# A graph layer's opening stage rearranged: row runs of nodes in five groups, normalised in place, with the next stage's weights, lists and first inputs loaded beside it

## The chip, the core and the metric

One core of a Trainium2 chip runs the whole kernel. Its engines work side by side, each through its own list of instructions: PE (matmuls; PEld is its weight load), DVE (vector), ACT (scalar functions), POOL (GpSimd) and SP, which here only issues DMA transfers. Engines wait for each other on semaphores. The metric is the device time of one execution in microseconds (us); lower is better.

## The reference

A graph layer followed by a mixture of experts, on 6250 nodes of 256 features and 100000 edges sorted by destination. Cut to what matters here:

```python
def graph_layer(h, src, dst, rbf, W1, b1, W2, b2, U1, c1, U2, c2):
    gate = sigmoid(silu(rbf @ W1 + b1) @ W2 + b2)        # per edge
    aggr = segment_sum(gate * h[src], dst, num_segments=6250)
    return h + (silu(concatenate([h, aggr], -1) @ U1 + c1) @ U2 + c2)

x = x + graph_layer(layernorm(x), src, dst, edge_attr, ...)
x = x + experts(layernorm(x))                            # top 2 of 8 experts
```

The change concerns `layernorm(x)` (the stage that writes the normalised rows to memory, where the edges gather them) and what has to be ready before the first edge can be worked on.

## The kernel before

The kernel runs four stages one after the other: `normalise`, `edges`, `nodes`, `experts`. Each stage is an `nc.Block()` in which every engine has its own hand-written program, and a barrier of all engines stands between two stages. What sets the order around the change is therefore the order in which each engine's program is written, and its waits.

**normalise** holds the padded 6272 rows in 49 tiles of 128 nodes. Seven groups (`NG`) of seven tiles (`GT`) are loaded by SP; partition p of tile t in group g holds node g·896 + t·128 + p, so each partition's part of a load is seven separate rows of 1 KB. Per group DVE computes mean and variance (`statistics`: seven BN_STATS at L195, seven BN_AGGR at L198, one TENSOR_SCALAR at L200), ACT takes the root (L141), DVE makes reciprocal root and shift (`scales`: L72 to L76 and L208, six short instructions), ACT writes the normalised tiles into one of three buffers `hout` (seven ACTIVATEs, L150) and issues their store into `scaled_h` itself (L156). DVE works two groups ahead of ACT.

Beside that, POOL writes a table of node numbers (`node`, an IOTA of 128x6336, L119) and zeroes the sums (`aggr`, a MEMSET of 128x12672, L121). DVE opens with `spans`: from the destination lists (`rows`, 98x1024) it finds for each of the 196 superblocks of 512 edges the first node and the number of 64-node windows (L171 to L176). That goes to memory and back onto one partition (POOL, L124 and L126), DVE makes the table of windows from it (`window_table`, L180 to L190, ahead of the last group's scales), and POOL stores the table to `seg_table` (L128).

**edges** begins after the barrier with SP loading ten sets of constants: source list, both copies of w1, w2, b1, three copies of b2, destination list, table, and the table broadcast to 128 partitions (`starts`, L297 to L306), then the first two pairs of edge inputs (L312, L313). POOL zeroes `b2parts`, fills `one`, waits for the source list, and issues gathers, four per superblock (L332), into four buffers: the gathers of superblock k wait for the message of k-4. DVE waits for all ten constants (semaphore `consts_in`), splits the weights and bias (L224, L225, L414 to L416), and subtracts each superblock's first node from the destinations (L417). Only then come the per-superblock steps: ACT rounds the inputs (L373), DVE takes the remainder (L426), PE runs the first layer (L539, L540), ACT the silu, PE the second layer, ACT the tanh (L360), DVE multiplies by the gathered rows (the message, L439).

```python
            dve.wait_ge(consts_in, 16 * NCONST)
            split_weight(nc.vector, chain, w1hi[:], w1lo[:], w1f[:])
            ...
            for k in range(NS):
                u = k % 4
                if k >= 4:
                    pool.wait_ge(msg_done, k - 3)
```

## Time and profile before

| What | Value |
|---|---|
| Median of three runs | 1796.6 us (1793.2 to 1800.2) |
| Profiled execution | 1794.84 us; its span in the trace 1793.1 us |
| PE, DVE, ACT, POOL busy over the span | 88%, 73%, 59%, 60% |
| Mean granted clock of TensorE | 0.954 of full speed |
| Instructions | 35812 |

The span is what the trace covers, from its first to its last instruction; the execution's own time has another 1.7 us around it. Busy shares are means over stages that have different limits, so what a change in the first stage is worth has to be read from the rows of that stage. In the rows further down, times are microseconds from the start of the span, a name such as `edge_p` is a tile's name behind its stage's name, and what stands in square brackets is the idle time of the engine before the instruction and what ended it.

### The profile page before, as it was taken

The page shows a single profiled execution, that of the slowest core. Times are in us where ns is not written, and L with a number is a line of the kernel's source. Part 1 is how long each engine was busy: PE and PEld are TensorE (multiplying, and loading weights), DVE is VectorE, ACT ScalarE, POOL GpSimd, SP SyncE. Part 2 cuts the span into 40 slices and gives each one's busy share as a digit, 9 for nine tenths or more (in the row PEclk, how much of TensorE's full clock was granted, in tenths as well). Part 3 has the DMA queues.
Part 4 walks back from the last instruction along what each step waited for, and adds up shares of the span by engine and source line. Part 5 has one row for each costly group of instructions (what it writes and reads, how often), then busy time and mean ns, then how long its engine had stood idle before and what let it go on. Part 6 is the DMA issues. An engine that isn't in the chain of part 4 may idle for free. (4 is left out here: it accounts for less than half of the span.)

```text
span 1793.1 us, 35812 instructions
## 1 busy us (share of the span) xinstructions
PE 1570.9 (88%) x11528; PEld 1316.4 (73%) x11529; DVE 1311.8 (73%) x2331; ACT 1055.1 (59%) x1413; POOL 1083.0 (60%) x1023
## 2 busy tenths in 40 slices
PE   0299999999999999999999994999820999999896
PEld 0288888888888888888888882666620889888785
DVE  8388888888888888888888882567643666675664
ACT  4388888888888888888888871232200334433332
POOL 4377777777777777777777750055552355454454
PEclk9999999999999999999999996999955999999998
DMA  7665665656556566565665644244223355655554
GB/s 234 180 160 150 155 157 149 161 151 156 155 150 162 150 156 155 150 162 149 158 154 151 160 109 144 83 146 165 87 98 131 83 107 85 127 103 93 99 114 64
DMA packets 136025, 246.71 MB, mean 138 GB/s; under 512 B 21636, under 2 KB 92679, under 8 KB 135978
## 3 DMA queue, kind: packets, MB, share of 16 engines
q0 software_dynamic: 59136, 131.08, 30.5%
q1 hardware_dynamic: 63912, 100.26, 21.2%
q10 hardware_dynamic: 12932, 14.85, 2.6%
q8 instruction: 19, 0.31, 0.1%
q14 instruction: 26, 0.21, 0.0%
HBM read 200.74 MB, written 45.36 MB: 137 GB/s over the span
## 5 line engine op out<-in xcount | busy, mean ns | idle before, releaser
L332 POOL DMA_INDIRECT edge_ghs<-scaled_h,edge_src x784 | 759.7, 969 | 246.9 <-issue 238.2
L560 PE MATMUL edge_p<-edge_w2f,edge_hid 128*128 128x256 f32 x1568 | 354.6, 379 | 0.0
L560 PEld LDWEIGHTS edge_p<-edge_w2f,edge_hid 128*128 128x128 f32 x1568 | 298.2, 190 | 49.6 <-issue 0.3
L1189 POOL DMA_INDIRECT out<-exp_y,exp_index x116 | 194.8, 1679 | 226.3 <-DVE exp_y L1296 192.2
L439 DVE SCALAR_TENSOR_TENSOR edge_p<-edge_p,edge_ghs 128x1024 f32<-128x1024 f32 x196 | 241.5, 1232 | 114.5 <-ACT edge_p L360 114.5
L360 ACT ACTIVATE edge_p<-edge_p 128x1024 f32<-128x1024 f32 x196 | 197.6, 1008 | 173.7 <-PE edge_p L564 105.1
L446 DVE TENSOR_TENSOR edge_mlo<-edge_p,edge_mhi 128x1024 f16<-128x1024 f32 x196 | 239.0, 1219 | 12.2 <-ACT edge_mhi L366 11.9
L539 PE MATMUL edge_p<-edge_xs,edge_w1hi 128*128 128x512 f32 x392 | 171.5, 438 | 77.6 <-DVE edge_xs L426 76.2
L562 PE MATMUL edge_p<-edge_w2hi,edge_hhi 128*128 128x256 f32 x784 | 238.7, 305 | 0.0
L564 PE MATMUL edge_p<-edge_w2hi,edge_hlo 128*128 128x256 f32 x784 | 220.8, 282 | 0.0
L563 PE MATMUL edge_p<-edge_w2lo,edge_hhi 128*128 128x256 f32 x784 | 220.1, 281 | 0.0
L366 ACT ACTIVATE edge_mhi<-edge_p 128x1024 f16<-128x1024 f32 x196 | 200.0, 1021 | 3.1 <-DVE aggr L466 3.1
L1225 ACT ACTIVATE exp_g<-exp_p,exp_b1c 128x512 f32<-128x512 f32 x116 | 79.9, 689 | 189.5 <-PE exp_p L1367 189.5
L562 PEld LDWEIGHTS edge_p<-edge_w2hi,edge_hhi 128*128 128x128 f32 x784 | 148.5, 189 | 11.4
L540 PE MATMUL edge_p<-edge_xs,edge_w1lo 128*128 128x512 f32 x392 | 156.6, 399 | 0.0
L563 PEld LDWEIGHTS edge_p<-edge_w2lo,edge_hhi 128*128 128x128 f32 x784 | 148.3, 189 | 2.5
L564 PEld LDWEIGHTS edge_p<-edge_w2hi,edge_hlo 128*128 128x128 f32 x784 | 147.7, 188 | 0.0
L1379 PE MATMUL exp_p<-exp_w2hi,exp_ghi 128*128 128x256 f32 x464 | 131.5, 283 | 13.0 <-DVE exp_glo L1326 13.0
L750 POOL DMA_INDIRECT lists<-node_f,node_ia x49 | 52.9, 1079 | 148.4 <-DVE node_ib L1018 135.6
L426 DVE TENSOR_TENSOR edge_xs<-edge_x,edge_xs 64x512 fp32r<-64x512 f32 x196 | 135.0, 689 | 9.5 <-ACT edge_xs L373 3.4
L539 PEld LDWEIGHTS edge_p<-edge_xs,edge_w1hi 128*128 128x128 f32 x392 | 74.7, 191 | 86.1 <-DVE edge_dstf L417 75.8
L373 ACT ACTIVATE edge_xs<-edge_x 128x512 fp32r<-128x512 f32 x196 | 121.8, 622 | 17.1 <-DMA edge_x<-in_rbf 17.1
(198 smaller groups left out, 3362.2 us busy)
## 6 DMA issues: line engine op xcount, KB each, us to landing
edge_x<-in_rbf SPq DMA_DIRECT2D x196, 256.0 KB
exp_rows<-lists SPq DMA_DIRECT2D x30, 520.0 KB, 4.2
edge_ghs<-scaled_h,edge_src POOLq DMA_INDIRECT x784, 2.8
norm_x<-in_x SPq DMA_DIRECT2D x7, 896.0 KB, 11.2
scaled_h<-norm_h ACTq DMA_DIRECT2D x7, 896.0 KB, 4.0
node_x<-in_x SPq DMA_DIRECT2D x7, 896.0 KB, 5.5
node_h<-scaled_h SPq DMA_DIRECT2D x7, 896.0 KB, 9.9
out<-node_x SPq DMA_DIRECT2D x7, 896.0 KB, 4.3
```

The costliest lines, as they stand in the source:

```text
L332: nc.gpsimd.indirect_dma_start(out=ghs[u][:, t, :], out_offset=None, in_=scaled_h, in_offset=bass.IndirectOffsetOnAxis(ap=src[:, column:co ...
L360: nc.scalar.activation(p2[u][:], p2[u][:], ACT.Tanh, scale=0.5).then_inc(tanh_done, 1)
L366: nc.scalar.activation(mhi[u][:], p2[u % 2][:].rearrange("p t d -> p (t d)"), ACT.Copy).then_inc(mhi_done, 1)
L439: nc.vector.scalar_tensor_tensor(out=p2[u % 2][:], in0=p2[u % 2][:], scalar=1.0, in1=ghs[u][:], op0=ALU.add, op1=ALU.mult).then_inc(msg_do ...
L446: nc.vector.tensor_tensor(mlo[u][:], p2[u % 2][:].rearrange("p t d -> p (t d)"), mhi[u][:], ALU.subtract).then_inc(mlo_done, 1)
L539: mm(p1[:, c, :], w1hi[:, cols], xs[u % 2][:], start=True, stop=False)
L540: last = mm(p1[:, c, :], w1lo[:, cols], xs[u % 2][:], start=False, stop=True)
L560: last = mm(out, hid[:, c, edge], w2f[:, c, :], start=False, stop=end)
L562: mm(out, hhi[:, c, edge], w2hi[:, c, :], start=False, stop=False)
L563: mm(out, hhi[:, c, edge], w2lo[:, c, :], start=False, stop=False)
L564: last = mm(out, hlo[:, c, edge], w2hi[:, c, :], start=False, stop=end)
L1189: nc.gpsimd.indirect_dma_start(out=out, out_offset=bass.IndirectOffsetOnAxis(ap=index[:, t:t + 1], axis=0), in_=y[:, t, :], in_offset=None ...
```

## The change

**normalise.** The 49 tiles become five groups of 7, 12, 12, 12 and 6 (`PARTS`). Partition p now holds nodes 49p to 49p+48, so a group is one run of 6 to 12 KB per partition. ACT writes the normalised values over the inputs, the `hout` buffers go, and SP issues the stores, each when its group is ready. The minus one half of the Newton step moves into the variance (and is undone by `scale=-2.0` in the root), which makes `scales` five instructions long. POOL zeroes `aggr` first, then `b2parts`, fills `one`, sends the spans to memory, and writes `node` after that. ACT issues the loads of weights, biases and both lists at its start. SP loads the first group of rows, the destination rows, the other groups, and the first two pairs of edge inputs.

**Behind the last group** DVE makes the table (`segment_table`, now kept in the chip's memory, no store) and then does what opened `edges`: the splits and the subtraction (`edge_parts`). The broadcast of first nodes to 128 partitions is a matmul of ones with one row instead of a load from memory.

**edges** has no constants to load or prepare; its tiles come in as `keep` (`EdgeTiles`). The per-superblock steps are as before, and so are `nodes` and `experts`.

`scaled_h` holds row n of node n in both versions, so what the edges gather is the same; only which partition works on a node differs.

POOL's list, from the end of the program's own constants to its first gathers; before (`[waits ...]` are the semaphores an instruction waits for):

```order
L119 IOTA node 128x6336
L121 MEMSET aggr 128x12672
L124 DMA seg_scratch<-norm_span_i 98x2x2 [waits norm_span_ready,norm_start_made]
L126 DMA norm_flat<-seg_scratch 1x14x28 [waits norm_span_out]
L128 DMA seg_table<-norm_table 16x1x49 [waits norm_table_ready]
L80 UNCONDITIONAL_BRANCH [waits norm_table_out]
L321 UNCONDITIONAL_BRANCH [waits barrier_Pool_Activation_PE_DVE_SP_gather]
L323 MEMSET edge_b2parts 128x256
L324 MEMSET edge_one 128x128
```

and after:

```order
L157 MEMSET aggr 128x12672
L158 MEMSET edge_b2parts 128x256
L159 MEMSET edge_one 128x128
L161 DMA seg_scratch<-norm_span_i 98x2x2 [waits norm_span_ready]
L162 ISA
L162 IOTA node 128x6336
L165 DMA norm_flat<-seg_scratch 1x14x28 [waits norm_span_out]
L106 UNCONDITIONAL_BRANCH [waits norm_start_made,norm_flat_in]
L368 UNCONDITIONAL_BRANCH [waits barrier_Pool_Activation_PE_DVE_SP_gather]
L376 DMA edge_ghs<-scaled_h,edge_src 128x256 x16
```

The IOTA has moved from ahead of the long MEMSET to behind the sending of the spans, which DVE makes; two MEMSETs have moved across the barrier, and the store of the table is gone.

DVE's list at the barrier between the two stages (the two branches are the end of one stage and the start of the next); before:

```order
L76 TENSOR_TENSOR norm_rstd<-norm_rstd,norm_std 128x7 [waits norm_vector_step]
L208 SCALAR_TENSOR_TENSOR norm_shift<-norm_mean_var,norm_rstd 128x7 [waits norm_vector_step]
L80 UNCONDITIONAL_BRANCH
L398 UNCONDITIONAL_BRANCH [waits barrier_Pool_Activation_PE_DVE_SP_release]
L224 CAST edge_w1hi<-edge_w1f 128x256 [waits edge_consts_in]
L225 TENSOR_TENSOR edge_w1lo<-edge_w1f,edge_w1hi 128x256 [waits edge_prep]
L224 CAST edge_w2hi<-edge_w2f 128x512 [waits edge_prep]
L225 TENSOR_TENSOR edge_w2lo<-edge_w2f,edge_w2hi 128x512 [waits edge_prep]
L416 CAST edge_b2parts<-edge_b2f 1x256 [waits edge_parts_zero,edge_prep]
```

and after:

```order
L280 TENSOR_TENSOR norm_b2f<-norm_b2f,edge_b2parts 1x256 [waits norm_vector_step]
L281 CAST edge_b2parts<-norm_b2f 1x256 [waits norm_vector_step]
L284 TENSOR_TENSOR edge_dstf<-norm_dst,norm_starts 128x784 [waits norm_starts_done,norm_lists_in,norm_vector_step]
L106 UNCONDITIONAL_BRANCH [waits norm_ready]
L440 UNCONDITIONAL_BRANCH [waits barrier_Pool_Activation_PE_DVE_SP_release]
L445 TENSOR_TENSOR edge_xs<-edge_x,edge_xs 64x512 [waits edge_xhi_done] x3
L452 TENSOR_TENSOR edge_hlo<-edge_p,edge_hhi 128x1024 [waits edge_hi_done]
```

The fourteen instructions from the first CAST to the subtraction now stand ahead of the barrier, and the first instruction behind it is the remainder of the first inputs.

The diff, cut to its core:

```diff
+PARTS = (7, 12, 12, 12, 6)
...
-        x_v = x.rearrange("(g t p) d -> g p t d", p=P, t=GT)
-        h_v = scaled_h.rearrange("(g t p) d -> g p t d", p=P, t=GT)
+        x_v = x.rearrange("(p t) d -> p t d", p=P)
+        h_v = scaled_h.rearrange("(p t) d -> p t d", p=P)
...
         def _(pool):
+            nc.gpsimd.memset(aggr[:], 0.0).then_inc(start_made, 1)
+            nc.gpsimd.memset(keep.b2parts[:], 0.0).then_inc(parts_zero, 1)
+            nc.gpsimd.memset(keep.one[:], 1.0).then_inc(start_made, 1)
+            pool.wait_ge(span_ready, 1)
+            pool.dma_start(seg_scratch.rearrange("(a p) c -> p a c", a=2), span_i[:]).then_inc(span_out, 16)
             nc.gpsimd.iota(node[:], pattern=[[1, AW]], base=0, channel_multiplier=0,
                            allow_small_or_imprecise_dtypes=True).then_inc(start_made, 1)
-            nc.gpsimd.memset(aggr[:], 0.0).then_inc(start_made, 1)
-            pool.wait_ge(start_made, 2)
-            pool.wait_ge(span_ready, 1)
-            pool.dma_start(seg_scratch.rearrange("(a p) c -> p a c", a=2), span_i[:]).then_inc(span_out, 16)
             pool.wait_ge(span_out, 16)
             pool.dma_start(flat[:], seg_scratch.rearrange("(o s) c -> o s c", o=1)).then_inc(flat_in, 16)
-            pool.wait_ge(table_ready, 1)
-            pool.dma_start(seg_table, table[:]).then_inc(table_out, 16)
-            pool.wait_ge(table_out, 16)
+            pool.wait_ge(flat_in, 16)
+            pool.wait_ge(start_made, 3)
...
         def _(sp):
+            load(0)
             sp.dma_start(rows[:], dst_rows).then_inc(rows_in, 16)
-            for g in range(NG):
-                sp.dma_start(xin[g][:], x_v[g]).then_inc(x_in[g], 16)
+            for g in range(1, GS):
+                load(g)
+            for q in range(2):
+                keep.load_x(sp, rbf, q, q)
+            for g in range(GS):
+                sp.wait_ge(h_ready, g + 1)
+                sp.dma_start(h_v[:, begin[g]:begin[g] + PARTS[g], :], xin[g][:]).then_inc(h_out, 16)
+            sp.wait_ge(h_out, 16 * GS)
...
         def _(act):
+            act.dma_start(w1f[0:NRBF, :], w1).then_inc(weights_in, 16)
+            act.dma_start(w1f[NRBF:P, :], w1).then_inc(weights_in, 16)
+            act.dma_start(keep.w2f[:], w2.rearrange("(c p) n -> p c n", p=P)).then_inc(weights_in, 16)
+            for row in BIAS_ROWS:
+                act.dma_start(b2f[row:row + 1, :], b2).then_inc(weights_in, 16)
+            act.dma_start(keep.b1c[:], b1).then_inc(b1_in, 16)
+            act.dma_start(dst[:], dst_cols).then_inc(lists_in, 16)
+            act.dma_start(keep.src[:], src_cols).then_inc(lists_in, 16)
...
-                if g >= 3:
-                    act.wait_ge(h_out[g % 3], 16 * (g // 3))
-                for t in range(GT):
-                    last = nc.scalar.activation(hout[g % 3][:, t, :], xin[g][:, t, :], ACT.Identity,
+                for t in range(n):
+                    last = nc.scalar.activation(xin[g][:, t, :], xin[g][:, t, :], ACT.Identity,
...
-                act.wait_ge(h_ready, g + 1)
-                act.dma_start(h_v[g], hout[g % 3][:]).then_inc(h_out[g % 3], 16)
...
-                inverse_root(nc.vector, link, rstd[g % 3][:], std[g % 3][:], var[g % 3][:])
+                link(nc.vector.reciprocal(r, t))
+                link(nc.vector.tensor_tensor(t, r, r, ALU.mult))
+                link(nc.vector.tensor_tensor(t, t, v, ALU.mult))
+                link(nc.vector.scalar_tensor_tensor(out=r, in0=t, scalar=1.5, in1=r, op0=ALU.add, op1=ALU.mult))
...
             spans()
             statistics(0)
             statistics(1)
-            for g in range(NG):
+            for g in range(GS):
                 scales(g)
-                if g + 2 < NG:
+                if g + 2 < GS:
                     statistics(g + 2)
-                if g == NG - 2:
-                    window_table()
+            segment_table()
+            edge_parts()
...
+        def _(pe):
+            pe.wait_ge(ready, 1)
+            pe.wait_ge(first_ready, 1)
+            nc.tensor.matmul(starts[:], onef[:], first_f[:], start=True, stop=True).then_inc(starts_done, 1)
...
-def edges(nc, node, aggr, rbf, src_cols, dst_cols, scaled_h, seg_table, w1, b1, w2, b2):
+def edges(nc, keep, node, aggr, rbf, scaled_h):
...
         def _(sp):
-            sp.dma_start(src[:], src_cols).then_inc(src_in, 16)
-            sp.dma_start(w1f[0:NRBF, :], w1).then_inc(consts_in, 16)
...
-            sp.dma_start(table[:], seg_table).then_inc(consts_in, 16)
-            sp.dma_start(starts[:], seg_table[0].partition_broadcast(P)).then_inc(consts_in, 16)
...
         def _(pool):
-            nc.gpsimd.memset(b2parts[:], 0.0).then_inc(parts_zero, 1)
-            nc.gpsimd.memset(one[:], 1.0).then_inc(parts_zero, 1)
-            pool.wait_ge(src_in, 16)
...
         def _(dve):
-            dve.wait_ge(consts_in, 16 * NCONST)
-            split_weight(nc.vector, chain, w1hi[:], w1lo[:], w1f[:])
-            split_weight(nc.vector, chain, w2hi[:], w2lo[:], w2f[:])
```

## Rows read from the trace of the kernel before

**Rows 1.** Windows: stretch, its length, busy us (instructions) per engine, clock, DMA share, GB/s.

```profile
5.00:20.00 15.00, 0.00 (x0) 0.00 (x0) 14.86 (x13) 0.00 (x0) 13.47 (x3) 1.00 1.10 349
...
76.00:1084.00 1008.00, 1000.89 (x8232) 846.37 (x8232) 847.42 (x1078) 818.93 (x1076) 749.03 (x774) 1.00 0.59 151
```

**Rows 2.** Timeline, 66 to 77 us: start, duration, engine, line, operation, out<-in, count [idle].

```profile
68.75 0.29 DVE L224 CAST edge_w1hi<-edge_w1f 128x256 fp32r<-128x256 f32 x1 [17.82 <-DMA edge_starts<-seg_table]
...
71.66 1.15 ACT L373 ACTIVATE edge_xs<-edge_x 128x512 fp32r<-128x512 f32 x2 [17.14 <-DMA edge_x<-in_rbf]
...
75.33 1.29 DVE L426 TENSOR_TENSOR edge_xs<-edge_x,edge_xs 64x512 fp32r<-64x512 f32 x2
...
76.17 0.77 PE L539 MATMUL edge_p<-edge_xs,edge_w1hi 128*128 128x512 f32 x1 [76.17 <-DVE edge_xs L426]
```

**Rows 3.** Timeline, 46 to 60 us: the table, the last group, the stage's end.

```profile
47.29 0.25 DVE L183 CAST norm_flat_f<-norm_flat 1x196 f32<-1x196 int32 x1
...
49.57 0.33 DVE L190 CAST norm_table<-norm_upto 1x196 int32<-1x196 f32 x1
...
50.97 3.55 ACT L150 ACTIVATE norm_h<-norm_x,norm_shift,norm_rstd 128x256 f32<-128x256 f32 x7 [1.26 <-DVE norm_shift L208]
54.55 0.37 ACTq L156 DMA_DIRECT2D scaled_h<-norm_h  x1
...
59.03 0.31 POOL L323 MEMSET edge_b2parts<- 128x256 bf16 x1 [8.31 <-POOLq L80]
```

**Rows 4.** Timeline, 0 to 18 us: POOL's long writes and DVE's spans.

```profile
0.93 5.41 POOL L119 IOTA node<- 128x6336 f32 x1 [0.40 <-PEq L80]
...
4.91 1.98 DVE L171 CAST norm_dst_rows_f<-norm_dst_rows 98x1024 f32<-98x1024 int32 x1 [4.76 <-DMA norm_dst_rows<-in_dst_rows]
6.29 11.19 POOL L121 MEMSET aggr<- 128x12672 f32 x1
...
9.50 8.01 DVE L175 CAST norm_span_i<-norm_span 98x4 int32<-98x4 f32 x1
```

**Rows 5.** Timeline, 17 to 35 us: the first two groups.

```profile
17.62 2.38 DVE L195 BATCH_NORM_STATS2 norm_stats<-norm_x 128x6 f32<-128x256 f32 x7
18.42 0.99 POOL L124 DMA_DIRECT2D seg_scratch<-norm_span_i  x1 [0.94 <-DVE norm_span_i L176]
...
23.82 0.19 DVE L72 RECIPROCAL norm_rstd<-norm_std 128x7 f32<-128x7 f32 x1
...
25.05 3.55 ACT L150 ACTIVATE norm_h<-norm_x,norm_shift,norm_rstd 128x256 f32<-128x256 f32 x7 [0.90 <-DVE norm_shift L208]
```

**Rows 6.** Timeline, 1363 to 1367 us, in the experts stage.

```profile
1364.97 1.80 POOL L1181 MEMSET exp_b2parts<- 128x2048 f32 x1
...
1365.28 1.51 DVE L1258 TENSOR_SCALAR exp_packed<-exp_upto 128x8 f32<-128x8 f32 x1
```

**Rows 7.** Groups by line, 0 to 60 us: shapes, count | busy us, mean ns | idle.

```profile
L150 ACT ACTIVATE norm_h<-norm_x,norm_shift,norm_rstd 128x256 f32<-128x256 f32 x49 | 24.8, 587 | 5.0 <-DVE norm_shift L208 5.0
L195 DVE BATCH_NORM_STATS2 norm_stats<-norm_x 128x6 f32<-128x256 f32 x49 | 16.6, 410 | 0.0
...
L198 DVE BATCH_NORM_AGGREGATE norm_mean_var<-norm_stats 128x2 f32<-128x6 f32 x49 | 4.0, 153 | 0.2
...
L141 ACT ACTIVATE norm_std<-norm_var 128x7 f32<-128x7 f32 x7 | 1.4, 197 | 21.6 <-DVE norm_var L200 21.6
```

**Rows 8.** The line of the stores, L156: issue to landing.

```profile
DMA to landing us min/median/max: 4.0/4.0/4.6
```

**Rows 9.** The line of the gathers, L332: ns min/median/max, first and last start, landing.

```profile
L332 POOL DMA_INDIRECT edge_ghs<-scaled_h,edge_src x784: 942/947/1392, 62.3 to 1065.1; - x196
...
DMA to landing us min/median/max: 2.6/2.8/6.9
```

**Rows 10.** The line of the messages, L439.

```profile
L439 DVE SCALAR_TENSOR_TENSOR edge_p<-edge_p,edge_ghs x196: 1222/1233/1233, 87.2 to 1077.7; 128x1024 f32<-128x1024 f32 x196
```

**Rows 11.** Timeline, 62 to 90 us, POOL: the seventeenth gather.

```profile
88.72 1.27 POOL L332 DMA_INDIRECT edge_ghs<-scaled_h,edge_src  x1 [5.89 <-DVE edge_p L439]
```

More of the change, by code:

```diff
@@ new lines, with __init__, load_x @@
+class EdgeTiles:
+    def __init__(self, nc, ctx):
+        a = Alloc(nc, ctx, "edge")
+        self.w1hi, self.w1lo = a.sb("w1hi", [P, D], F32R), a.sb("w1lo", [P, D], F32R)
+        self.w2f = a.sb("w2f", [P, DC, D])
+        self.w2hi, self.w2lo = a.sb("w2hi", [P, DC, D], F32R), a.sb("w2lo", [P, DC, D], F32R)
+        self.b1c = a.sb("b1c", [P, DC])
+        self.b2parts = a.sb("b2parts", [P, D], BF16)
+        self.one = a.sb("one", [P, P], BF16)
+        self.src = a.sb("src", [P, NS * ST], I32)
+        self.dstf = a.sb("dstf", [P, NS * ST])
+        self.table = a.sb("table", [1, NS, 4], I32)
+        self.xr = [a.sb(f"x{i}", [P, 2 * SUP]) for i in range(2)]
+        self.x_in = [a.sem(f"x_in{i}") for i in range(2)]
+    def load_x(self, sp, rbf, q, u):
+        cols = bass.ds(q * (2 * SUP), 2 * SUP)
+        sp.dma_start(self.xr[u][0:NRBF, :], rbf[:, cols]).then_inc(self.x_in[u], 16)
+        sp.dma_start(self.xr[u][NRBF:P, :], rbf[:, cols]).then_inc(self.x_in[u], 16)
@@ L90, in normalise @@
+        var = [a.sb(f"var{i}", [P, most]) for i in range(3)]
+        std = [a.sb(f"std{i}", [P, most]) for i in range(3)]
+        shift = [a.sb(f"shift{i}", [P, most]) for i in range(3)]
+        w1f = a.sb("w1f", [P, D])
+        b2f = a.sb("b2f", [P, D])
+        dst = a.sb("dst", [P, NS * ST], I32)
         rows = a.sb("dst_rows", [HALF_S, 2, SUP], I32)
@@ L95, in normalise @@
         flat_f = a.sb("flat_f", [1, NS])
+        first_f = a.sb("first_f", [1, NS])
         zeros = a.sb("zeros", [1, NS])
         upto = a.sb("upto", [1, NS])
-        table = a.sb("table", [1, NS, 4], I32)
-        x_in = [a.sem(f"x_in{i}") for i in range(NG)]
-        h_out = [a.sem(f"h_out{i}") for i in range(3)]
+        onef = a.sb("onef", [1, P])
+        starts = a.ps("starts", [P, NS])
+        x_in = [a.sem(f"x_in{g}") for g in range(GS)]
+        h_out = a.sem("h_out")
         h_ready = a.sem("h_ready")
         rows_in = a.sem("rows_in")
+        weights_in = a.sem("weights_in")
+        lists_in = a.sem("lists_in")
+        b1_in = a.sem("b1_in")
         span_ready = a.sem("span_ready")
@@ L1402, in build @@
         with nc.sbuf_tensor("aggr", [P, DC, AW], F32) as aggr:
[L1403 to L1405 removed]
+            with ExitStack() as stage:
+                node = stage.enter_context(nc.sbuf_tensor("node", [P, AW], F32))
+                keep = EdgeTiles(nc, stage)
+                normalise(nc, keep, node, aggr, x, scaled_h, dst_rows, seg_scratch, rbf, src_cols, dst_cols,
+                          w1, b1, w2, b2)
+                edges(nc, keep, node, aggr, rbf, scaled_h)
             nodes(nc, aggr, fill, x, scaled_h, lists, out, u1, c1, u2, c2, gate_w, gate_b)
```

165 lines of the change are left out of this document (67 added, 98 removed).

## The prediction

> **What bounds the kernel now.** I read the windows by stage first. From 76 to 1084 us PE is busy for 1000.89 of 1008 us at full granted clock [rows 1]: the edges stage runs at PE's pace, so whatever brings its first matmul forward brings the end forward by as much, unless something else in that stage falls behind (a rival below). Next I read the timeline just ahead of that stage. The first matmul starts at 76.17, released by the remainder of the first inputs at 75.33; DVE had come to that only after its constants, whose first CAST starts at 68.75 after 17.82 us of waiting for the last constant to land [rows 2]. The edges stage itself begins at 59.03, the last store having been issued at 54.55 [rows 3] and landed 4.0 later [rows 8], at 58.55: 0.5 us go from landing to stage start. So two lengths count: when `normalise` ends (59.0), and how long from there to the first matmul (17.1).
>
> **From stage start to first matmul.** All ten loads and the fourteen DVE instructions (68.75 to 75.33, 6.6 us) leave this stretch [rows 2]. What stays is a rounding of inputs on ACT (1.15 for two, 0.6 each), the remainder on DVE (1.29 for two, 0.7 each) and the hand-overs: 1.5 us. The first matmul comes at stage start + 1.5, against + 17.1 before: 15.6 us less, if what moved is hidden inside `normalise` and that stage ends no later.
>
> **When DVE's statistics start.** The trace shows DVE held by POOL twice. The CAST at 4.91 takes 1.98 and ends 0.55 after the IOTA does (0.93 + 5.41 = 6.34); the four-column CAST at 9.50 takes 8.01 and ends with the MEMSET, at 17.5 [rows 4]. Statistics start at 17.62 [rows 5]. With the MEMSET first, it runs from 0.93 for 10.64 (11.19 less the 0.55 in which the first CAST held it), to 11.57. The first CAST, whose rows now land behind 0.9 MB of others, needs them only by then: 1.3 MB at 349 GB/s [rows 1] is 3.8 us, far inside even if ACT's loads take half the rate. It ends at 12.1; to the second CAST it is 2.61 as before (6.89 to 9.50), and that, no longer held, takes some 0.2: statistics start at 15.0, 2.6 us earlier.
>
> **The IOTA moved.** POOL begins to send the spans 0.80 after statistics start and takes 0.99 [rows 5]; the IOTA follows, 16.8 to 22.2. The first group's statistics take 3.1 (17.62 to 23.82 are two groups), so its last instruction, a seven-column TENSOR_SCALAR (L255), comes at 18.0, inside the IOTA. Is it held? The nearest row is an eight-column TENSOR_SCALAR in the experts stage: 1.51 us beside a MEMSET of POOL, which ends at 1366.8 just as it does [rows 6]. No row shows an odd count beside such work. I take it as held, since form and engine are the same: the second group starts at 22.3 instead of 18.1, 4.2 us lost. The Trainium skill (SBUF — State Buffer, "Who interferes with whom") says that `tensor_scalar` in a two-port mode and GpSimd lock each other out for a whole instruction, and VectorE: DVE Perf Modes, "What auto-detection actually checks", lets odd counts into that mode where source and destination are equal, as here; by that rule the instruction is held and the time is this forecast's, and no run here shows an odd count yet.
>
> **The groups.** A further tile costs DVE 0.33 (2.38 for seven BN_STATS of 0.41 each, overlapped [rows 5, 7]) plus 0.07 (BN_AGGR, 0.15 each [rows 7], overlapped alike), so twelve tiles take 3.1 + 5 x 0.4 = 5.1. Six scale instructions took 1.23 to ACT's start (23.82 to 25.05); five take 1.0. Second group 22.3 to 27.4, ACT's first run at 28.4 (25.05 before), third group to 33.4, ACT's second run at 34.4. From there ACT is the limit, since DVE needs 6.1 per twelve tiles and ACT 6.0 plus a root of 0.2 [rows 7]: its tiles come every 0.49 (3.55 for seven of 0.587), twelve take 6.0, six 3.1. Three twelves, a six and two roots: 34.4 + 18.1 + 3.1 + 0.4 = 56.0, against 54.5 before [rows 3]. The five-group form saves DVE some 3 us of short instructions, and ACT's own issue gaps go, but the hold eats both.
>
> **The stores.** A store of 0.92 MB lands 4.0 after issue [rows 8]; at 349 GB/s 2.6 of that is data, 1.4 fixed. The fourth store (1.57 MB) is issued at 52.9, the last (0.79 MB) queues behind it on SP: 52.9 + 1.4 + 4.5 + 2.3 = 61.1. No row shows runs of 12 KB. If they moved fast enough to leave only the last store, it would be 56.0 + 3.7 = 59.7; at the rate of the slowest of the seven stores (4.6, so 0.92 MB in 3.2 us, 287 GB/s) 62.5. I take 61.1, the rate of the nearest row. Stage start 61.6, first matmul 63.1: 13.1 us earlier than 76.17.
>
> **Cover.** DVE's table (47.29 to 49.9, 2.6 [rows 3], and 0.3 for a further CAST) and its 6.6 of splits start behind the last scales, near 48, and end near 58: 3 us before the last landing. Without that cover they would cost what passes 61. Loads on ACT (nine issues) stand ahead of its first root at 22 and cost nothing; SP's loads end long before its first store at 32. The one matmul needs a table made at 51. Sum: 1794.84 - 13.1 = 1781.7. The profiled execution lies 1.8 under the median of its three runs, so against that median I forecast 1796.6 - 13.1 = **1783.5**.
>
> **Rivals.** *Not held (odd counts pass).* The second group starts at 18.1, everything behind is 4.2 earlier: 1779.3. For it: no row shows a held odd count. Against: the same operation is held at eight columns.
>
> *A cover fails* (DVE behind the landing, long runs slower still than 62.5, or first inputs or code not at hand at stage start): 3 to 5 us more, 1787 to 1789. For it: nothing of edges has run at that point; against: every operand is loaded some 30 us before.
>
> *The gathers become the bound* (slower than before). POOL's 784 gathers start at 62.3 and the last at 1065.1 [rows 9]; the last message at 1077.7 [rows 10]. Before, sixteen gathers had a lead over PE: the seventeenth had waited 5.89 for the first message, and started at 88.72 [rows 11], 1.5 after that message (87.2). Now stage start and PE come together: the seventeenth starts after sixteen of 1.27, 20.5 after stage start, the first message at 1.5 + 11.0 = 12.5, so gathers stand 6.5 us closer to their messages. What was spare at the end, 1077.7 - 1065.1 - 2.8 (median landing) = 9.8, or 5.7 with the longest landing of 6.9, falls to 3.3, or -0.8. Behind the seventeenth the mean step of a gather is (1065.1 - 88.72)/767 = 1.273; the first sixteen took (88.72 - 5.89 - 0.95 - 62.3)/15 = 1.305 apart. If all went at that, 784 would take 1023 from 61.6, and the last message would come at 1088, 10 later than before: 1807. It decides from (1077.7 - 2.8 - 61.6)/784 = 1.292 a gather. Against it: the first sixteen ran beside DVE's CASTs, which have left that stretch, and most gathers take 0.947 [rows 9] with 0.3 between, 1.25. The Trainium skill (SBUF — State Buffer, same section) says that a DVE instruction with two SBUF inputs contends with a GpSimd one that reads SBUF; by that rule gathers are held a little once per superblock by DVE's comparisons and catch up otherwise, and the spare would not shrink.
>
> **How the numbers follow.** Held, as forecast: 0.62; not held: 0.20; a cover fails: 0.14; gathers bound: 0.04. The first case by itself is 1783.5 with 1.4 less for quick stores, 1.4 more for slow ones, and 2 either way for a median of three runs: 1780 to 1787. For 8 in 10 the range must take in the second case and part of the third: 1777 to 1789. Some 0.5% (9 us, 1787.6) is what a measurement of this kernel can tell from no change; faster: 0.62 x 0.95 + 0.20 + 0.14 x 0.4 = 0.85; slower: 0.03; same: 0.12.
>
> **What would show it.** In the changed trace: `aggr`'s MEMSET ends near 11.6 and the first BN_STATS starts near 15.0 (else the first term is wrong); L255's first instruction takes over 4 us (forecast) or 0.17 (first rival); ACT's last run ends near 56 or 52; the last store lands near 61 or 57; first matmul 1.5 after stage start (else a cover failed); DVE's messages wait for ACT and not for gathers (else the last rival); everything from first matmul to the end as long as before (1717 us). A first matmul at 63 with an unchanged total would mean that the edges stage lost the gain.

## The result, and the profile after

The changed kernel takes 1769.5 us (median of four runs, 1767.0 to 1771.6); the kernel before 1798.4 (four runs, 1793.2 to 1802.5). The ratio is 0.985, with a 95% interval of 0.983 to 0.986: 1.5% faster, where 0.7% was forecast, and 7.5 us below the forecast range (1777 to 1789). The two profiled executions have spans of 1768.9 and 1793.1, 24.2 us apart; the remaining 4.7 between the medians lie in how far each profiled execution is from its median, so the accounting below goes by the spans.

The first view is the timeline of the changed kernel from 0 to 59 us (columns as in [rows 2]). It answers to [rows 2 to 5].

```profile
0.82 10.66 POOL L157 MEMSET aggr<- 128x12672 f32 x1 [0.29 <-POOLq L1462]
...
8.52 3.50 DVE L226 CAST norm_dst_rows_f<-norm_dst_rows 98x1024 f32<-98x1024 int32 x1 [6.41 <-DMA norm_dst_rows<-in_dst_rows]
...
14.91 2.38 DVE L250 BATCH_NORM_STATS2 norm_stats<-norm_x 128x6 f32<-128x256 f32 x7
...
16.40 5.44 POOL L162 IOTA node<- 128x6336 f32 x1
...
17.93 3.94 DVE L255 TENSOR_SCALAR norm_var<-norm_mean_var 128x7 f32<-128x7 f32 x1
18.02 5.62 DVE L250 BATCH_NORM_STATS2 norm_stats<-norm_x 128x6 f32<-128x256 f32 x12
...
25.60 4.01 DVE L250 BATCH_NORM_STATS2 norm_stats<-norm_x 128x6 f32<-128x256 f32 x12
25.71 3.55 ACT L207 ACTIVATE norm_x<-norm_x,norm_shift,norm_rstd 128x256 f32<-128x256 f32 x7 [0.69 <-DVE norm_shift L268]
...
31.73 6.00 ACT L207 ACTIVATE norm_x<-norm_x,norm_shift,norm_rstd 128x256 f32<-128x256 f32 x12 [0.74 <-DVE norm_shift L268]
...
37.76 6.00 ACT L207 ACTIVATE norm_x<-norm_x,norm_shift,norm_rstd 128x256 f32<-128x256 f32 x12
...
43.77 8.95 ACT L207 ACTIVATE norm_x<-norm_x,norm_shift,norm_rstd 128x256 f32<-128x256 f32 x18
...
52.63 0.97 DVE L284 TENSOR_TENSOR edge_dstf<-norm_dst,norm_starts 128x784 f32<-128x784 int32 x1
57.18 1.15 ACT L415 ACTIVATE edge_xs<-edge_x 128x512 fp32r<-128x512 f32 x2 [4.47 <-PEq L106]
57.84 1.29 DVE L445 TENSOR_TENSOR edge_xs<-edge_x,edge_xs 64x512 fp32r<-64x512 f32 x2 [4.24 <-ACT edge_xs L415]
...
58.58 0.79 PE L556 MATMUL edge_p<-edge_xs,edge_w1hi 128*128 128x512 f32 x1 [12.41 <-DVE edge_xs L445]
```

Read from the bottom: the first matmul comes at 58.58 (76.17 before, 63.1 forecast), 1.4 after the stage's first instruction at 57.18. DVE's last preparation (L284) ends at 53.60, 3.6 us before that instruction, so the splits and lists are covered. ACT's last normalised tile is written at 52.72 (56.0 forecast); what still holds the stage's end is the last store, issued at 52.74.

The second view is of lines: the stores (L182, answering to [rows 8]; all five, then the last by itself, with its size and its median to landing), the gathers (L376, to [rows 9]), the messages (L458, to [rows 10]) and the first instruction of the nodes stage, which marks the end of the edges stage (L748; below it the same instruction of the kernel before, L731). Columns: engine, operation, count, ns min/median/max, first and last start.

```profile
DMA to landing us min/median/max: 3.9/5.0/5.7
...
scaled_h<-norm_x SPq DMA_DIRECT2D x1, 768.0 KB, 4.0
...
L376 POOL DMA_INDIRECT edge_ghs<-scaled_h,edge_src x784: 946/946/1516, 57.9 to 1047.7; - x196
...
L458 DVE SCALAR_TENSOR_TENSOR edge_p<-edge_p,edge_ghs x196: 1224/1233/1233, 70.7 to 1053.8; 128x1024 f32<-128x1024 f32 x196
...
L748 POOL MEMSET node_ident<- x1: 204/204/204, 1060.5 to 1060.5; 128x128 f32 x1
...
L731 POOL MEMSET node_ident<- x1: 205/205/205, 1084.1 to 1084.1; 128x128 f32 x1
```

By these, the 24.2 us stand as follows.

| Stretch | Before, us | After, us | Gain, us |
|---|---|---|---|
| Start to first matmul | 76.17 | 58.58 | 17.6 |
| First matmul to the nodes stage | 1007.9 | 1002.0 | 6.0 |
| Nodes stage | 279.0 | 278.1 | 0.9 |
| Experts stage | 430.0 | 430.2 | -0.2 |

The forecast had 13.1 in the first row and nothing in the others. So 4.5 us of gain were missed ahead of the first matmul, and 6.0 in a stage whose steps the change leaves as they were. (The last two rows say nothing: over all the profiles of this document the nodes stage takes 276.3 to 280.5 and the experts stage 426.4 to 432.0.) The 196 messages show where in the edges stage: from first to last they take 990.5 us before and 983.1 after, 5.079 and 5.042 for a step from one to the next. The stage as a whole gains 1.4 less. Of that, 0.3 lie behind the last message, and the first message comes 12.1 after the first matmul instead of 11.0: in the first superblock six of the sixteen second-layer matmuls start 347 to 427 ns apart before the others go at 216, where in the kernel before only one gap was long (360). Why is not shown; the granted clock of that stretch reads 1.00 (full speed) in both.

What the rows say of the miss ahead of the first matmul is that the held L255 is there (3.94 us), as forecast, and yet the twelve BN_STATS behind it take 5.62, only 1.6 more than the 4.01 that the next twelve take. For the edges stage two theories came out of the traces. **A:** its tiles lie at other addresses than before (four tiles of constants have left the stage's list, so the others moved down). **G:** its gathers run some 6 us later against PE's steps, as the prediction worked out, and something in a step goes better for it. Both kernels below tell the two apart.

### The profile page after: what moved, and what is told of

Its sections match the earlier page's. It is cut to its first block and busy times, and to the rows that moved or that the text cites. A ratio compares the mean times of both kernels' runs of the same rounds, so it can differ in the third digit from the quotient of the medians.

```text
span 1768.9 us, 35785 instructions
## 1 busy us (share of the span) xinstructions
PE 1564.4 (88%) x11530; PEld 1313.2 (74%) x11531; DVE 1301.8 (74%) x2314; ACT 1052.0 (59%) x1411; POOL 1073.8 (61%) x1022
## 5 line engine op out<-in xcount | busy, mean ns | idle before, releaser
L376 POOL DMA_INDIRECT edge_ghs<-scaled_h,edge_src x784 | 752.1, 959 | 272.2 <-issue 238.6
L577 PE MATMUL edge_p<-edge_w2f,edge_hid 128*128 128x256 f32 x1568 | 355.7, 380 | 0.0
L577 PEld LDWEIGHTS edge_p<-edge_w2f,edge_hid 128*128 128x128 f32 x1568 | 299.7, 191 | 49.2 <-issue 0.3
L458 DVE SCALAR_TENSOR_TENSOR edge_p<-edge_p,edge_ghs 128x1024 f32<-128x1024 f32 x196 | 241.6, 1233 | 111.4 <-ACT edge_p L402 111.4
L402 ACT ACTIVATE edge_p<-edge_p 128x1024 f32<-128x1024 f32 x196 | 197.6, 1008 | 170.6 <-PE edge_p L581 100.7
L452 DVE TENSOR_TENSOR edge_hlo<-edge_p,edge_hhi 128x1024 fp32r<-128x1024 f32 x98 | 120.0, 1225 | 16.7 <-ACT edge_hhi L397 13.1
L1397 PE MATMUL exp_p<-exp_w2lo,exp_ghi 128*128 128x256 f32 x464 | 130.6, 281 | 0.0
```

The source lines that it names most:

```text
L376: nc.gpsimd.indirect_dma_start(out=ghs[u][:, t, :], out_offset=None, in_=scaled_h, in_offset=bass.IndirectOffsetOnAxis(ap=src[:, column:co ...
L402: nc.scalar.activation(p2[u][:], p2[u][:], ACT.Tanh, scale=0.5).then_inc(tanh_done, 1)
L458: nc.vector.scalar_tensor_tensor(out=p2[u % 2][:], in0=p2[u % 2][:], scalar=1.0, in1=ghs[u][:], op0=ALU.add, op1=ALU.mult).then_inc(msg_do ...
L577: last = mm(out, hid[:, c, edge], w2f[:, c, :], start=False, stop=end)
```

## Experiments on the edges stage

**Addresses back, in the changed kernel.** Four unused tiles put every tile of the edges stage where it was before.

```diff
+        a.sb("pad0", [P, D])
         self.w1hi, self.w1lo = a.sb("w1hi", [P, D], F32R), a.sb("w1lo", [P, D], F32R)
...
+        a.sb("pad1", [P, D])
         self.b2parts = a.sb("b2parts", [P, D], BF16)
...
+        a.sb("pad2", [P, NS * ST])
         self.dstf = a.sb("dstf", [P, NS * ST])
+        a.sb("pad3", [P, NS * ST])
         self.table = a.sb("table", [1, NS, 4], I32)
```

> The changed kernel with four unused tiles put between the tiles of the edges stage, so that each of them lies again at the address that it had in the kernel before (the split weights from 93,600, the two turned x tiles from 127,488); nothing else differs. Theory A (the 6.0 us that the edges stage gained, 1007.9 to 1002.0 from its first matmul to the nodes stage, come from where its tiles lie): first matmul still at 58.6, the edges stage back at 1008, the whole some 6 us longer than the changed kernel, a profiled span of 1775. Theory G (they come from the gathers, which run 6.3 us later against the steps than before): edges stage 1002, span 1769, as the changed kernel.

**New addresses, in the kernel before.** Four tiles (`w1f`, `b2f`, `dst`, `starts`) are only taken after all others.

```diff
-        w1f = a.sb("w1f", [P, D])
         w1hi, w1lo = a.sb("w1hi", [P, D], F32R), a.sb("w1lo", [P, D], F32R)
...
         ohx = a.sb("onehot_extra", [P, ST, WIN], F16)
+        w1f = a.sb("w1f", [P, D])
+        b2f = a.sb("b2f", [P, D])
+        dst = a.sb("dst", [P, NS * ST], I32)
+        starts = a.sb("starts", [P, NS, 4], I32)
```

> The kernel before with four of the edges stage's tiles (w1f, b2f, dst, starts) taken last, so that all others lie where they lie in the changed kernel; its stages and its order are those of the kernel before. Theory A (addresses): first matmul at 76.2 as before, the edges stage 1002 instead of 1007.9, span 1787 instead of 1793.1. Theory G (the gathers' place in the step): edges stage 1008, span 1793.

The line of the messages and the mark of the stage's end, first of the changed kernel at the old addresses, then of the kernel before at the new ones:

```profile
L462 DVE SCALAR_TENSOR_TENSOR edge_p<-edge_p,edge_ghs x196: 1223/1233/1233, 70.6 to 1060.8; 128x1024 f32<-128x1024 f32 x196
...
L752 POOL MEMSET node_ident<- x1: 205/205/205, 1067.5 to 1067.5; 128x128 f32 x1
```

```profile
L439 DVE SCALAR_TENSOR_TENSOR edge_p<-edge_p,edge_ghs x196: 1223/1233/1233, 87.9 to 1071.0; 128x1024 f32<-128x1024 f32 x196
...
L731 POOL MEMSET node_ident<- x1: 206/206/206, 1077.4 to 1077.4; 128x128 f32 x1
```

The messages take 990.2 us in the changed kernel at the old addresses, and 983.1 in the old kernel at the new ones: each kernel shows the other's pace. The edges stage measures 1009.1 and 1000.7. The times follow: 1777.0 us (7.4 over the changed kernel's 1769.5) and 1788.0, the latter 0.995 of the kernel before (0.993 to 0.997). The order of the gathers was left alone in both, so G falls and A holds: the addresses are shown as the cause. The kernel before gets faster by 6.2 us by the spans (1793.1 to 1786.9), 9.6 by the medians, from taking four tiles in another place.

Which instructions feel it is shown by the groups of PE by line and shape (columns as in [rows 7]); the kernel before, then the changed one:

```profile
L562 PE MATMUL edge_p<-edge_w2hi,edge_hhi 128*128 128x256 f32 x784 | 238.7, 305 | 0.0
L564 PE MATMUL edge_p<-edge_w2hi,edge_hlo 128*128 128x256 f32 x784 | 220.8, 282 | 0.0
L563 PE MATMUL edge_p<-edge_w2lo,edge_hhi 128*128 128x256 f32 x784 | 220.1, 281 | 0.0
...
L540 PE MATMUL edge_p<-edge_xs,edge_w1lo 128*128 128x512 f32 x392 | 156.6, 399 | 0.0
```

```profile
L579 PE MATMUL edge_p<-edge_w2hi,edge_hhi 128*128 128x256 f32 x784 | 238.4, 304 | 0.0
L580 PE MATMUL edge_p<-edge_w2lo,edge_hhi 128*128 128x256 f32 x784 | 219.1, 279 | 0.0
L581 PE MATMUL edge_p<-edge_w2hi,edge_hlo 128*128 128x256 f32 x784 | 218.9, 279 | 0.0
...
L557 PE MATMUL edge_p<-edge_xs,edge_w1lo 128*128 128x512 f32 x392 | 154.5, 394 | 0.0
```

These are the matmuls whose operands are in the rounded format (fp32r): the first layer (inputs `xs`, weights `w1hi`, `w1lo`) and, in every second superblock, the second layer (`hhi`, `hlo`, `w2hi`, `w2lo`). Recorded durations overlap, so the distance from one start to the next says more: averaged over superblocks 40 to 179, the odd ones take 4.793 us before and 4.734 after, the even ones 5.380 and 5.366, and all of it is in these matmuls (single ones up to 9 ns shorter, a few up to 4 longer). Those of unrounded operands (L560, now L577) start 216 ns apart in both. PE is busy throughout, so what they save reaches the end in full: 3136 such matmuls (784 + 2352), 2.4 ns each on average, are the 7.4 us.

**Which address.** Next come pads of other sizes in the changed kernel. Here "weights" stands for the split weights, "working tiles" for `x`, `xs`, `hid`, `hhi`, `hlo` and those behind them.

```diff
+        a.sb("pad", [P, 32])
         self.xr = [a.sb(f"x{i}", [P, 2 * SUP]) for i in range(2)]
```

> The changed kernel with an unused tile of 128 bytes a partition ahead of the edges stage's x tiles: from there on every tile lies 128 bytes higher (xs0 at 119,296, a multiple of 512 as in the kernel before; in the changed kernel it lies 384 above one), the split weights stay. Theory A1 (the place of the working tiles within 512 bytes sets the speed of the matmuls of rounded operands): edges stage 1008, span 1775. A2 (the region of the memory in which they lie) and A3 (the place of the split weights): edges stage 1002 to 1001, span 1768.

```diff
+        a.sb("pad", [P, 2048])
         self.xr = [a.sb(f"x{i}", [P, 2 * SUP]) for i in range(2)]
```

> The same pad, but of 8192 bytes: the working tiles lie 8 KB higher, 128 bytes below their addresses in the kernel before, and as in the changed kernel 384 above a multiple of 512. A1 (place within 512 bytes): edges stage 1002, span 1768. A2 (region): edges stage 1008, span 1775. A3 (the split weights' place): 1002.

```diff
+        a.sb("pad", [P, 256])
         self.w1hi, self.w1lo = a.sb("w1hi", [P, D], F32R), a.sb("w1lo", [P, D], F32R)
```

> A pad of 1024 bytes ahead of the split weights: these lie at exactly their addresses in the kernel before (93,600 and 97,696), the working tiles 1024 bytes higher than in the changed kernel, again 384 above a multiple of 512. A3 (the split weights' place): edges stage 1008, span 1775. A1 and A2: edges stage 1002, span 1768.

The 128 bytes make the stage slow (1012.8 us, more than the 1008 expected), 8 KB and 1 KB leave it fast (1001.7 and 1001.0). So the region of the memory (A2) and the place of the weights (A3) fall, and theory A1 is left, the place within 512 bytes. But A1 as written said "the place of the working tiles", and the distance between these and the weights had changed with it. So three more, which set the place (P) against the distance (D):

```diff
+        a.sb("pad", [P, 32])
         self.w1hi, self.w1lo = a.sb("w1hi", [P, D], F32R), a.sb("w1lo", [P, D], F32R)
```

> The changed kernel with a pad of 128 bytes ahead of the split weights: weights and working tiles all lie 128 bytes higher, so the working tiles are at multiples of 512 as in the slower runs, but their distance to the weights is that of the changed kernel (480 within 512 bytes; 96 in the slower runs). Theory P (the place itself within 512 bytes decides): edges stage 1008 to 1013, span 1776. Theory D (the distance between the two operands of a matmul decides, however both lie): edges stage 1002 to 1001, span 1768.

```diff
+        a.sb("pad", [P, 64])
         self.xr = [a.sb(f"x{i}", [P, 2 * SUP]) for i in range(2)]
```

> The changed kernel with a pad of 256 bytes ahead of the x tiles: the working tiles lie 128 above a multiple of 512 and 224 from the weights within 512 bytes. No theory here gives a direction: if only multiples of 512 are slow (P) or only a distance of 96 (D), the edges stage is 1002, span 1768; if every place has its own speed, it is between 1000 and 1013 and the rows of the matmuls of rounded operands differ from both patterns.

```diff
+        a.sb("pad", [P, 8])
         self.xr = [a.sb(f"x{i}", [P, 2 * SUP]) for i in range(2)]
```

> The changed kernel with a pad of 32 bytes ahead of the x tiles: working tiles and weights lie at the same place within 512 bytes (416), distance 0. If a shared place hurts: edges stage over 1008. If only the multiples of 512 (P) or the distance of 96 (D) hurt: 1002, span 1768.

The line of the messages, of the kernel with 128 bytes ahead of the working tiles, then with 128 bytes ahead of all the stage's tiles, then with 32 bytes ahead of the working tiles:

```profile
L459 DVE SCALAR_TENSOR_TENSOR edge_p<-edge_p,edge_ghs x196: 1223/1233/1233, 70.9 to 1064.5; 128x1024 f32<-128x1024 f32 x196
```

```profile
L459 DVE SCALAR_TENSOR_TENSOR edge_p<-edge_p,edge_ghs x196: 1223/1233/1233, 70.7 to 1053.8; 128x1024 f32<-128x1024 f32 x196
```

```profile
L459 DVE SCALAR_TENSOR_TENSOR edge_p<-edge_p,edge_ghs x196: 1223/1233/1233, 70.5 to 1062.0; 128x1024 f32<-128x1024 f32 x196
```

All the address runs together (places within 512 bytes; the distance is working tiles less weights, also within 512; messages from first to last):

| Kernel | Weights | Working tiles | Distance | Messages, us | Edges stage, us |
|---|---|---|---|---|---|
| before | 416 | 0 | 96 | 990.5 | 1007.9 |
| changed, old addresses | 416 | 0 | 96 | 990.2 | 1009.1 |
| changed, +128 on working tiles | 416 | 0 | 96 | 993.6 | 1012.8 |
| changed, +32 on working tiles | 416 | 416 | 0 | 991.5 | 1010.2 |
| changed | 416 | 384 | 480 | 983.1 | 1002.0 |
| before, new addresses | 416 | 384 | 480 | 983.1 | 1000.7 |
| changed, +8192 on working tiles | 416 | 384 | 480 | 983.1 | 1001.7 |
| changed, +1024 on all | 416 | 384 | 480 | 983.1 | 1001.0 |
| changed, +128 on all | 32 | 0 | 480 | 983.1 | 1002.1 |
| changed, +256 on working tiles | 416 | 128 | 224 | 983.1 | 1001.8 |

The last row but one decides between the place itself (P) and the distance (D). Its working tiles lie at the very addresses of the third row, at a multiple of 512; only the weights and the constants beside them lie 128 bytes higher, and it is fast to 0.1 us where the third row is slow. So neither operand's place by itself sets the pace.

D held only in part of what was expected of it. For the run with 32 bytes it had named 96 alone as a slow distance and expected 1002; 1010.2 was measured, so 0 is slow too (and P, which expected 1002 as well, falls a second time). What is left is a sorting after the fact: distances of 0 and 96 are slow, 224 and 480 fast, and all ten kernels fall on the side that this gives them. It is not the whole rule. The third row is 3 us slower than the first two at the same distance within 512 bytes; its whole distance is 7 KB shorter (26,720 bytes from `w1hi` to `xs0` against 33,888). The 512 itself is a yardstick that no run tests: within 1024 bytes the ten sort alike. And one distance doesn't describe all of these matmuls: at 0 the even superblocks, where only the first layer is rounded, take 5.368 us a step, as in the changed kernel (5.366), and the odd ones 4.818 against 4.734; at 96, in the kernel before, both are slower (5.380 and 4.793).

The medians go the same way: 1768.0, 1768.4, 1768.2 and 1769.7 us for the fast four with a pad, 1779.0 and 1776.9 for the slow two. What in the chip does this is not shown; no run moved one operand of one layer alone.

## Experiments on the first stage

**The variance by an operation that isn't held.** The seven-column TENSOR_SCALAR becomes an operation on two tensors; no part of the result changes.

```diff
-                nc.vector.tensor_scalar(var[g % 3][:, part], mv[g % 3][:, part, 1], EPS, -0.5 * H_SCALE ** -2,
-                                        ALU.add, ALU.mult).then_inc(var_ready, 1)
+                nc.vector.scalar_tensor_tensor(out=var[g % 3][:, part], in0=mv[g % 3][:, part, 1], scalar=EPS,
+                                               in1=factor[:, part], op0=ALU.add, op1=ALU.mult)\
+                    .then_inc(var_ready, 1)
...
+            nc.vector.memset(factor[:], -0.5 * H_SCALE ** -2)
```

> The changed kernel with the variance made by an operation of two tensors (a tile filled with the factor takes the place of the second scalar), a form that was not held beside GpSimd's work in the stage start; one more memset of that tile. Theory Q (behind the held instruction up to seven statistics of the next group go on, so the hold costs only 5.62 - 4.01 = 1.6 us): first matmul at 57.0 instead of 58.6, span 1767. Rival F (the hold costs the 3.9 us that the held instruction lasts, as the prediction had it): first matmul at 54.7, span 1765. Rival N (the end of the stage start is set by something else, such as the loads of x): first matmul unchanged at 58.6.

Timeline of this kernel, DVE and PE:

```profile
17.93 0.17 DVE L256 SCALAR_TENSOR_TENSOR norm_var<-norm_mean_var,norm_factor 128x7 f32<-128x7 f32 x1
18.02 4.01 DVE L251 BATCH_NORM_STATS2 norm_stats<-norm_x 128x6 f32<-128x256 f32 x12
...
56.99 0.80 PE L559 MATMUL edge_p<-edge_xs,edge_w1hi 128*128 128x512 f32 x1 [12.39 <-DVE edge_xs L448]
```

The hold is gone (0.17 us), and the first matmul comes at 56.99, 1.59 earlier. That is theory Q, within 0.02 of what the twelve BN_STATS had lost (5.62 - 4.01 = 1.61); F (54.7) and N (58.6) fall. Of the changed kernel, the same stretch cut off at the end of the hold shows why:

```profile
17.93 3.94 DVE L255 TENSOR_SCALAR norm_var<-norm_mean_var 128x7 f32<-128x7 f32 x1
18.02 3.86 DVE L250 BATCH_NORM_STATS2 norm_stats<-norm_x 128x6 f32<-128x256 f32 x7
```

Seven of the next group's BN_STATS, which don't need the held result, have their start recorded while the held instruction still stands, 0.326 us apart, so that 2.3 of its 3.9 us are worked off in the meantime. (Their ends are all recorded with the end of the hold.) The eighth would have been due at 20.31 and starts at 21.90: this gap is the 1.6. Why it stops at seven is not shown. The median is 1767.4 us.

**Rows of 1 KB again.** The rows go back to one node per partition and tile; groups, order and sizes stay.

```diff
-        x_v = x.rearrange("(p t) d -> p t d", p=P)
-        h_v = scaled_h.rearrange("(p t) d -> p t d", p=P)
+        x_v = x.rearrange("(t p) d -> p t d", p=P)
+        h_v = scaled_h.rearrange("(t p) d -> p t d", p=P)
```

> The changed kernel with the rows of x and of the normalised table again node by node over the partitions (runs of 1 KB in memory) in place of runs of nodes per partition (12 KB for a group of twelve); the five groups, the order and all sizes as they are. Theory R (the long runs carry the stores, which the changed kernel moves at 400 to 460 GB/s where the kernel before had 349): the last two stores land 2 us later or more, first matmul at 60.5 to 62, close to the 63.1 of the prediction, the loads of x slower as well. Rival (the rate doesn't depend on the runs, and the last store is early because the fourth is done by then): first matmul at 58.6 as in the changed kernel. Edges stage 1002 either way.

Issue to landing of the five stores, the last store by itself, from the windows by stretch (columns as in [rows 1]) the loads between 12 and 16 us, and the first matmul of this kernel; then the same window of the changed one:

```profile
DMA to landing us min/median/max: 5.3/5.9/6.0
...
scaled_h<-norm_x SPq DMA_DIRECT2D x1, 768.0 KB, 5.3
...
12.00:16.00 4.00, 0.00 (x0) 0.00 (x0) 3.86 (x10) 0.00 (x0) 1.10 (x3) 1.00 1.08 357
...
59.88 0.80 PE L556 MATMUL edge_p<-edge_xs,edge_w1hi 128*128 128x512 f32 x1 [13.70 <-DVE edge_xs L445]
```

```profile
12.00:16.00 4.00, 0.00 (x0) 0.00 (x0) 3.86 (x10) 0.00 (x0) 1.09 (x3) 1.00 1.03 422
```

With all 16 DMA engines busy in both, this stretch moves 357 GB/s where the rows go in runs of 1 KB, and 422 where they go in runs of 12 KB. The median store lands after 5.9 us instead of 5.0, the last one after 5.3 instead of 4.0. ACT ends at 52.7 in both, and the first matmul comes at 59.88 instead of 58.58: the run length is worth 1.3 us at the end of the stage. That is R's direction, but under the 2 us and more that it had named; the rival (no change) is wrong. It is also what the prediction's store term lacked. The median, 1768.7 us, does not differ from the changed kernel's: 1.3 us is below what the whole time can tell, and only the first matmul in the trace resolves it.

**Loads and splits behind the stage again.** Weights, biases and first inputs are loaded by SP after the barrier and split there by DVE; lists and offsets stay beside the normalise.

```diff
         def _(sp):
             def load(q, u):
...
+            sp.dma_start(w1f[0:NRBF, :], w1).then_inc(weights_in, 16)
...
+            for q in range(2):
+                keep.load_x(sp, rbf, q, q)
...
+            dve.wait_ge(weights_in, 112)
+            split_weight(nc.vector, link, w1hi[:], w1lo[:], w1f[:])
+            split_weight(nc.vector, link, w2hi[:], w2lo[:], w2f[:])
...
+            pe.wait_ge(weights_split, 1)
```

> The changed kernel with the loads of the weights, the biases and the first inputs, and the splits of the weights, put back behind the normalise stage (by SP, ACT's start and DVE of the edges stage); the lists, their offsets and the table stay beside the normalise. Theory (these steps sit on the path between the stages, and the changed kernel hides them entirely): stage start still at 57.1; seven loads and four of the inputs at some 0.58 us each and some 3 to land, the splits of 5.2 us from about 64 on, then the first input's split: first matmul at 69.7 instead of 58.6, span 1780. Rival (they were hidden behind the ten or more gathers, or the matmuls catch up afterwards): the messages end no later than in the changed kernel, span 1769. Edges stage from its first matmul 1002 or less.

Timeline of this kernel:

```profile
57.15 0.57 SPq L347 DMA_DIRECT2D edge_w1f<-in_w  x1
...
63.08 0.29 DVE L73 CAST edge_w1hi<-edge_w1f 128x256 fp32r<-128x256 f32 x1 [14.71 <-DMA edge_b2f<-in_b]
...
68.79 1.29 DVE L437 TENSOR_TENSOR edge_xs<-edge_x,edge_xs 64x512 fp32r<-64x512 f32 x2
...
69.63 0.77 PE L565 MATMUL edge_p<-edge_xs,edge_w1hi 128*128 128x512 f32 x1 [23.45 <-DVE edge_xs L437]
```

The first matmul comes at 69.63, as expected to 0.1 us, and the edges stage takes 1001.0 from there, so nothing is caught up: the median is 1780.7, 11.2 over the changed kernel. This part of the change, hidden, is worth 11 us; by subtraction the other 4.6 of the 15.6 belong to the lists, the offsets and the table, which stayed hidden here and were not tried by themselves.

**Statistics ahead of the segments' bounds.** The first kernel of this section (e3 in the expectation), with two steps of DVE exchanged.

```diff
-            spans()
             statistics(0)
+            spans()
             statistics(1)
```

> The kernel of e3 (variance by an operation that isn't held) with the statistics of the first group ahead of the segments' bounds on DVE: the first group's rows land some 6 us in, and the bounds' first cast is held until GpSimd's big memset ends at 12.0 anyway. Theory (DVE's order sets ACT's start, and ACT's runs the first matmul): the first group's statistics lie in the idle time and the hold ahead of 12.0, the second group's begin at 15.0 instead of 18.0, all that follows 3.0 us earlier, first matmul at 54.0 instead of 57.0, edges stage 1001 to 1002, span 1763 to 1765. Rival L (the loads of x become the bound, since groups are wanted 3 us earlier): between 54 and 57. Rival H (the statistics of the first group are held by the memset themselves): 57.

Timeline of this kernel:

```profile
6.13 2.38 DVE L251 BATCH_NORM_STATS2 norm_stats<-norm_x 128x6 f32<-128x256 f32 x7 [4.01 <-DMA norm_x<-in_x]
8.55 0.58 DVE L254 BATCH_NORM_AGGREGATE norm_mean_var<-norm_stats 128x2 f32<-128x6 f32 x7
9.16 0.17 DVE L256 SCALAR_TENSOR_TENSOR norm_var<-norm_mean_var,norm_factor 128x7 f32<-128x7 f32 x1
9.25 3.02 DVE L227 CAST norm_dst_rows_f<-norm_dst_rows 98x1024 f32<-98x1024 int32 x1
...
15.16 4.01 DVE L251 BATCH_NORM_STATS2 norm_stats<-norm_x 128x6 f32<-128x256 f32 x12
...
21.26 3.55 ACT L208 ACTIVATE norm_x<-norm_x,norm_shift,norm_rstd 128x256 f32<-128x256 f32 x7 [0.70 <-DVE norm_shift L270]
...
54.12 0.80 PE L559 MATMUL edge_p<-edge_xs,edge_w1hi 128*128 128x512 f32 x1 [12.39 <-DVE edge_xs L448]
```

The fifteen instructions of the first three lines fit into the time in which DVE had waited for its rows and then for POOL's MEMSET; ACT starts at 21.26 and the first matmul at 54.12 (54.0 expected). The median is 1764.3 us, 0.981 of the kernel before (0.979 to 0.984): the fastest of the versions. By the first matmul it is 2.9 us ahead of the one without the exchange. Neither rival shows: behind the first group DVE waits for no load (L), and the first statistics take the 2.38 that they take elsewhere (H).

## Why the prediction was right in its direction and too small

**Leaving the stretch between stages (15.6 us): right.** From stage start to first matmul it is 1.4 (1.5 forecast); the loads put back cost what their rows say.

**Statistics at 15.0, 2.6 earlier: right** (14.91). The MEMSET ends at 11.48, the first CAST at 12.02, the next is short.

**The hold of L255: the mechanism right, the price wrong.** It is held (3.94 us, to the end of the IOTA at 21.84), and with it is answered that an odd count of columns is. The step that failed is "the second group starts at 22.3 instead of 18.1, 4.2 us lost": it took the engine as stopped for as long as the held instruction lasts. The cost was 1.6; the 2.6 that this leaves, and 0.1 from the statistics, are the 2.7 by which ACT's first run came early (25.71, not 28.4). For the same reason the first rival (not held, 4.2 us faster) had its price wrong: without the hold 1.6 are gained. The Trainium skill (SBUF — State Buffer, "Who interferes with whom") says that VectorE in a two-port mode and GpSimd lock each other out, and that the one that comes second is blocked for the whole instruction of the other; the trace agrees for the held instruction itself (3.94 us), and shows that its cost to the engine was less.

**ACT's runs: 0.6 too long.** Two roots were added to the path; the rows show 6.00 for twelve tiles and the next run 0.03 later (37.76), the root having started within the run before. Also, the last eighteen tiles are one run (8.95).

**The stores: 1.1 too long.** The prediction took 349 GB/s, "the rate of the nearest row", and had the last landing 5.1 after ACT's end; it was 4.0. With rows of 1 KB the same store takes 5.3: the price was about right for the row it came from, and the row was for another run length. The bound on the other side, 59.7 - 56.0 = 3.7, was the nearer one.

These three (2.7, 0.6 and 1.1) make 4.4 of the 4.5 us by which the first matmul was early.

**Cover: right.** DVE's splits and lists end at 53.60, 3.1 before the last landing (3 forecast).

**"Everything from first matmul to the end as long as before (1717 us)": the second step that failed.** It took 1710.3 against 1716.9, and 6.0 of the 6.6 less are the edges stage. The prediction weighed one way in which this stage could lose, the gathers. They never came last: each message waits for ACT's tanh, and the spare at the end is 1053.8 - 1047.7 - 2.9 (median landing) = 3.2, as worked out (3.3). It weighed none in which the stage could gain or lose without any instruction being moved. The addresses of its tiles were in the diff: `w1f`, `b2f`, `dst` and `starts` leave the stage's list, so the weights move down by 1024 bytes and the working tiles by 8320, and with that the distance between them goes from 96 to 480 within 512 bytes. The working gave that no price. No row of the trace of before tells its sign or size; that could only be had by a run such as that of the kernel before at the new addresses.

Of the 14.0 us between the forecast (1783.5) and the median (1769.5), 4.5 lie ahead of the first matmul, 6.6 behind it, and 2.9 in the profiled executions: the sum takes one 1.8 below its median, and the changed kernel's lies 1.1 above. All go one way, so no miss hid another. The range had room for the first part (1783.5 - 4.5 = 1779.0) and next to none for the second: the changed kernel at the old addresses takes 1777.0, the range's lower end.

## What to carry to other kernels

Where a stage runs at PE's pace, an unrelated change to what is allocated ahead of its tiles can move its matmuls; here it was 0.7% of the stage. Compare the start-to-start distances of the untouched matmuls before a gain or a loss is put down to the edit, and try a pad of a few hundred bytes as one of the cheap variants. A held instruction is priced by what its followers lose, read from the group of instructions behind it, and not by its own length. A DMA rate is taken from a row of the same run length; where there is none, the sum keeps a bound on either side.

## What the runs showed of the hardware

- Matmuls of rounded (fp32r) operands started nearer together or further apart with where the split weights and the working tiles lay to each other: 195 steps took 983.1 us at distances of 224 and 480 within 512 bytes, and 990.2 to 993.6 at 0 and 96, while matmuls of unrounded operands stayed at 216 ns. Moving both by 128 bytes changed nothing.
- A TENSOR_SCALAR of seven columns was held beside an IOTA of GpSimd (3.94 us, where one of twelve columns behind the IOTA took 0.17); a SCALAR_TENSOR_TENSOR of the same shape was not held (0.17). Seven BN_STATS were started behind the held one, so that the hold cost 1.6.
- With the 16 DMA engines busy, loads in runs of 12 KB moved 422 GB/s between 12 and 16 us, in runs of 1 KB 357.
